# Cross steps of a fused attention block: another order of value groups, score groups, maxima, splits, seam and tail

## The diff under test

The maxima of the next step get other places in a cross step. Value group 5 of the step before is placed between the first two score groups. The turns of the normalised rows stand at the end of their steps, and what ScalarE and GpSimd do with them comes a step later. In the first phase the statistics are split in two, and the accumulation of step NS - 3 is done in its own step. GpSimd's splits of keys and values are reordered. In the tail the last output projection takes psO before psM, the table of the Gelu is loaded before the last outputs are copied, and the reciprocals go bank by bank. Cut to its core:

```diff
@@ -246,7 +246,7 @@
         ff = FeedForward(sem)
-        maxima_at = {"S1": 0, "V5": 1, "K1": 2, "V0": 3, "V1": 4, "S4": 5, "V2": 6, "S5": 7}
+        maxima_at = {"V5": 0, "S1": 1, "K1": 2, "V0": 3, "S4": 4, "V2": 5, "S5": 6, "V3": 7}
         assert sorted(maxima_at.values()) == list(range(f2.C)) and f2.G == 7
...
@@ -285,13 +285,13 @@
             ring_scores(step, 3)
-            if step in turned_at:
-                ring_of["turned", step] = len(ring)
-                ring.append(turned_at[step])
             ring_scores(step, 4)
...
             ring_scores(step, 6)
+            if step in turned_at:
+                ring_of["turned", step] = len(ring)
+                ring.append(turned_at[step])
 
...
@@ -853,37 +846,50 @@
                     project_o(f1, NS - 1, 1, 0)
                     project_o(f1, NS - 1, 1, 1)
                     project_k(f, 1, 0)
+                else:
+                    values_high(f, s - 1, 5)
+                    maxima("V5")
+                    values_low(f, s - 1, 5)
                 score_tiles(f, s, 1)
-                maxima("S1")
-                if s:
-                    values(f, s - 1, 5)
+                if s == 0:
                     maxima("V5")
+                else:
+                    maxima("S1")
                     values(f, s - 1, 6)
                 if more:
                     project_k(f, s + 1, 1)
                 if s == 0:
-                    maxima("V5")
+                    maxima("S1")
                 maxima("K1")
-                for g in range(2, 6):
-                    score_tiles(f, s, g)
-                    maxima("S%d" % g)
-                    if not more and g == 3:
-                        side_products(f, s)
-                    values_high(f, s, g - 2)
-                    if g < 4:
-                        maxima("V%d" % (g - 2))
-                    values_low(f, s, g - 2)
-                    if g >= 4:
-                        maxima("V%d" % (g - 2))
-                    if g == 3 and s in turned_at:
-                        ring_free(ring_of["turned", s])
-                        (prepare if s == 2 else ff_transpose)(*((f, 1) if s == 2 else (0,)), turn_bank(s))
+                score_tiles(f, s, 2)
+                values(f, s, 0)
+                maxima("V0")
+                score_tiles(f, s, 3)
+                if not more:
+                    side_products(f, s)
+                values(f, s, 1)
+                score_tiles(f, s, 4)
+                maxima("S4")
+                values_high(f, s, 2)
+                maxima("V2")
+                values_low(f, s, 2)
+                score_tiles(f, s, 5)
+                maxima("S5")
+                values_high(f, s, 3)
+                maxima("V3")
+                values_low(f, s, 3)
                 if s + 2 < NS:
                     project_k(f, s + 2, 0)
                 score_tiles(f, s, 6)
                 if more:
                     side_products(f, s)
                 values(f, s, 4)
+                if s in turned_at:
+                    ring_free(ring_of["turned", s])
+                    if s == 2:
+                        prepare(f, 1, turn_bank(s))
+                    else:
+                        ff_transpose(0, turn_bank(s))
 
             def ff_transpose(b, bank):
 
...
@@ -976,8 +982,9 @@
             ff_hidden(0, 0)
-            for hh, bank in enumerate((psM, psO)):
-                pe.wait_ge(f2.o_sum, NS + 1)
+            for hh, bank in enumerate((psO, psM)):
+                pe.wait_ge((f2.o_sb, f2.o_sum)[hh], NS + 1)
+                pe.wait_ge(f2.o_sum, NS + hh)
                 project_pair(f2, NS - 1, range(hh * NT, (hh + 1) * NT),
...
@@ -988,11 +995,11 @@
             ff_hidden(1, 0)
+            ff_hidden(1, 1)
             ff_out_first(2)
-            ff_hidden(1, 1)
-            ff_out_first(3)
             ff_hidden(1, 2)
             ff_hidden(1, 3)
+            ff_out_first(3)
             for k, t in ((0, 0), (1, 0), (0, 1), (1, 1), (2, 0), (2, 1), (3, 0), (3, 1)):
...
@@ -1142,17 +1149,16 @@
                 exps(f, s, 1)
+                if s == 3:
+                    prepare_high(f, 1, 1)
+                if s == PREPF + 3:
+                    ff_turned_high(0)
                 if more:
...
                     cross_divided(f, s - 1)
-                if s == 2:
-                    prepare(f, 1, 1, turn_bank(s))
-                    prepare_high(f, 1, 1)
-                elif s in turned_at:
-                    ff_turned(0, turn_bank(s))
                 exps(f, s, 4)
...
@@ -1162,12 +1168,19 @@
                     q_high(f, s + 2, slot(f, s + 2))
+                if s == 2:
+                    prepare(f, 1, 1, turn_bank(s))
+                elif s in turned_at:
+                    ff_turned(0, turn_bank(s))
 
...
                                      scale=gcol[2]).then_inc(ff.h_rdy, 1)
+
+            def ff_turned_high(b):
+
                 act.wait_ge(ff.h_rdy, b + 1)
...
@@ -1207,12 +1220,12 @@
                 cross_step(f2, s)
+            nc.scalar.activation(warm[:, :], cols[:, 0:1], ACT.Gelu)
             act.wait_ge(f2.av_done, f2.G * NS)
...
                 nc.scalar.activation(osb[0:CT + 1, c], psO[0:CT + 1, c], ACT.Copy).then_inc(f2.o_sb, 1)
-            nc.scalar.activation(warm[:, :], cols[:, 0:1], ACT.Gelu)
             for k in range(FFB):
...
@@ -1395,27 +1411,33 @@
                 early_maxima(s, "scores")
-                if s == TURNED:
-                    prepare_xn(f, 1)
+                if s == 1:
+                    prepare_stats(f, 1)
                 if s - 1 == TURNED:
                     prepare_low(f, 1, 1)
-                if s == NS - 1:
-                    self_reciprocal(f, s - 2)
-                elif s >= 2:
+                if s >= 2:
                     self_accumulate(f, s - 2)
...
                     max_rows(f, s + 1)
+                    if s == 1:
+                        prepare_moments(f, 1)
                     v_low(f, s + 1)
                 early_maxima(s, "values")
+                if s == PREP2:
+                    prepare_stats(f2, 0)
                 if s == PREP2 + 1:
...
                     q_low(f, s + 2, slot(f, s + 2))
+                if s == TURNED - 1:
+                    prepare_xn(f, 1)
+                if s == PREP2:
+                    prepare_moments(f2, 0)
                 if s == FIRSTQ:
...
@@ -1447,16 +1467,17 @@
                 maxima(2)
-                if more:
-                    key_low(f, s + 1, 1)
                 if s == 1:
...
                     ff_norm(0)
+                if more:
+                    key_low(f, s + 1, 1)
                 maxima(3)
...
                     prepare_stats(f, 1)
+                    prepare_moments(f, 1)
                 if s == PREPF:
...
@@ -1484,15 +1505,14 @@
                 ff_product(0, 0)
-                dve.wait_ge(f.op_ps, s + 2)
                 dve.wait_ge(f.ev_rdy, 2 * s)
-                for hh, bank in enumerate((psM, psO)):
-                    last = nc.vector.reciprocal(rec[:, hh, :], bank[:, 0:NT * (D + 1)].rearrange(
-                        "p (t d) -> p t d", t=NT)[:, :, D])
-                last.then_inc(f.rec_rdy, 1)
-                dve.wait_ge(f.rec_rdy, s + 1)
-                dve.wait_ge(f.add_done, 2 * s)
-                for hh, bank in enumerate((psM, psO)):
+                for hh, bank in enumerate((psO, psM)):
+                    dve.wait_ge(f.op_ps, s + 1 + hh)
+                    nc.vector.reciprocal(rec[:, hh, :], bank[:, 0:NT * (D + 1)].rearrange(
+                        "p (t d) -> p t d", t=NT)[:, :, D]).then_inc(f.rec_rdy, 1)
+                    dve.wait_ge(f.rec_rdy, s + 1 + hh)
+                    if hh == 0:
+                        dve.wait_ge(f.add_done, 2 * s)
                     for t in range(NT):
...
@@ -1595,7 +1616,6 @@
                 self_step(f1, s)
-            self_add(f1, NS - 3)
             early_maxima(NS, "products")
...
@@ -1825,31 +1846,29 @@
                     add_products(f, s - 2)
-                if s == PREPC:
-                    split_keys(f, 1, 0)
-                if s == PREPC + 1:
-                    split_keys(f, 1, 3)
                 cross_low(f, s, 0)
+                cross_low(f, s, 1)
                 if s == PREPC:
                     split_keys(f, 1, 1)
-                cross_low(f, s, 1)
                 if s + 2 < NS:
...
                 cross_low(f, s, 3)
-                if s == PREPC:
-                    split_keys(f, 1, 2)
                 cross_low(f, s, 4)
...
                     norm_factor(f, 1)
-                if s == 2:
+                    split_values(f, 1, 0)
+                if s == 3:
                     turned_low(f, 1, 1)
-                if s == PREPF + 2:
+                if s == PREPF + 3:
                     ff_turned_low(0)
                 if s < PREPC:
-                    split_values(f, 1, s)
+                    split_values(f, 1, s + 1)
                 if s == PREPC - 1:
```

(15 more changed lines are left out.)

## The program it belongs to

```python
h = _ln(x, g1, be1)
x = _attn(h, h, Wq1, Wk1, Wv1, Wo1, bo1) + x          # 16 heads of 64, 256 rows
h = _ln(x, g2, be2)
x = _attn(h, context, Wq2, Wk2, Wv2, Wo2, bo2) + x    # context: 1601 rows of 96
h = _ln(x, g3, be3)
y = h @ Wp + bp
a, gate = (y[..., :FF_HID], y[..., FF_HID:])
x = a * jax.nn.gelu(gate, approximate=False) @ W2 + b2 + x

def _attn(x, ctx, Wq, Wk, Wv, Wo, bo):
    ...
    sim = jnp.einsum('bihd,bjhd->bhij', q, k) * scale
    attn = jax.nn.softmax(sim, axis=-1)
    out = jnp.einsum('bhij,bjhd->bihd', attn, v).reshape(b, n, INNER)
    return out @ Wo + bo
```

## Baseline

| what | before |
| --- | --- |
| time, median of 3 runs | 481.09 us (478.77 to 481.48) |
| the profiled execution's own time | 480.85 us |
| its span, slowest core (core 5) | 478.8 us |
| spans of the 8 cores | 473.4 to 478.8 us |
| mean granted TensorE clock of the cores | 0.989 to 0.996 |
| TensorE matmuls busy | 458.7 us (96%) |
| TensorE weight loads busy | 392.2 us (82%) |
| VectorE, ScalarE, GpSimd busy | 334.2, 334.0, 332.2 us |
| share of TensorE in the chain that ended last | 68% |

### Profiler output for the unedited kernel

One profiled execution on the slowest core, in us unless ns is written; L12 is line 12 of the kernel. 1 busy time (PEld: TensorE's weight loads), 2 busy tenths in 40 slices (PEclk: granted clock), 3 DMA queues, 4 the chain that ended last, 5 costly groups with the idle time before them and its releaser, 6 DMA issues.

```text
span 478.8 us, 11948 instructions; the slowest of 8 cores (473.4 to 478.8 us)
## 1 busy us (share of the span) xinstructions
PE 458.7 (96%) x4738; PEld 392.2 (82%) x4738; DVE 334.2 (70%) x501; ACT 334.0 (70%) x485; POOL 332.2 (69%) x356
## 2 busy tenths in 40 slices
PE   8899999998899999999999999999999999999996
PEld 8799998886778878888888788888888878888775
DVE  3687777975667676877768677877768677776244
ACT  3478887772767677777767677777767687776862
POOL 4249888562777696968789996976778595855641
PEclk9899999997999999999999999999999999999999
DMA  7944003400000000000000000000000000000000
GB/s 186 188 104 76 1 1 80 109 3 0 1 1 1 1 1 2 2 2 1 3 1 1 1 1 3 2 1 1 1 1 1 1 2 1 2 2 1 1 1 23
DMA packets 15794, 9.80 MB, mean 20 GB/s; under 512 B 11260, under 2 KB 14460, under 8 KB 15740
## 3 DMA queue, kind: packets, MB, share of 16 engines
q1 hardware_dynamic: 15308, 8.90, 8.8%
q10 hardware_dynamic: 432, 0.14, 0.1%
HBM read 8.77 MB, written 0.26 MB: 19 GB/s over the span
## 4 chain that ended last, share of the span: by engine, by line
PE 68%; ACT 8%; DVE 7%; POOL 5%; issue 4%; POOLq 0%; DVEq 0%; ACTq 0%
PE psO L700 18%; PE psA L630 9%; PE psB L630 8%; PE psM L700 7%; PE psS L574 4%; DVE mx L1251 4%; ACT XF L1087 4%; ACT XH L1088 3%; PE psB L728 3%; PE psS L738 3%; POOL XL L1757 2%; PE psB L541 2%; PE psS L581 2%; PE psA L605 2%; PE psO L667 1%
## 5 line engine op out<-in xcount | busy, mean ns | idle before, releaser
L1757 POOL TENSOR_TENSOR XL<-XF,XH 124x1024 fp32r<-124x1024 f32 x64 | 153.2, 2402 | 38.1 <-ACT XH L1088 37.9
L1251 DVE TENSOR_REDUCE mx<-psS 128x2 f32<-128x804 f32 x125 | 124.3, 995 | 64.5 <-PE psS L574 63.1
L1087 ACT ACTIVATE XF<-psA 124x1024 f32<-124x1024 f32 (+1 forms) x57 | 55.1, 967 | 36.0 <-PE psA L630 31.0
L1087 ACT ACTIVATE XF<-psB 124x1024 f32<-124x1024 f32 (+1 forms) x55 | 53.0, 964 | 31.4 <-PE psB L630 26.9
L700 PE MATMUL psO<-XH,cvH 64*97 64x512 f32 x208 | 67.3, 396 | 0.7 <-DVE osb L1309 0.7
L700 PE MATMUL psM<-XH,cvH 60*97 60x512 f32 (+1 forms) x208 | 67.4, 397 | 0.0
L700 PE MATMUL psO<-XL,cvH 64*97 64x512 f32 x208 | 66.1, 391 | 0.3 <-POOL XL L1757 0.2
L700 PE MATMUL psM<-XL,cvH 60*97 60x512 f32 (+1 forms) x208 | 66.2, 391 | 0.0
L700 PE MATMUL psO<-XH,cvL 64*96 64x512 f32 x208 | 66.0, 391 | 0.0
L700 PE MATMUL psM<-XH,cvL 60*96 60x512 f32 (+1 forms) x208 | 66.0, 390 | 0.0
L1297 DVE TENSOR_TENSOR XL<-XF,XH 124x1024 fp32r<-124x1024 f32 (+1 forms) x48 | 58.1, 1212 | 11.0 <-ACT XH L1088 11.0
(11 more groups left out here) (253 smaller groups left out, 1263.0 us busy)
## 6 DMA issues: line engine op xcount, KB each, us to landing
c_in<-in_ctxN SPq DMA_DIRECT2D x2, 558.0 KB
wvo<-in_wo SPq DMA_DIRECT2D x1, 512.0 KB, 11.7
raw_a<-in_wo SPq DMA_DIRECT2D x2, 256.0 KB, 7.8
raw_b<-in_wqT SPq DMA_DIRECT2D x2, 256.0 KB, 5.4
raw_b<-in_wkT SPq DMA_DIRECT2D x4, 128.0 KB, 3.8
raw_b<-in_wkT SPq DMA_DIRECT2D x8, 64.0 KB, 3.2
wqk<-in_wp SPq DMA_DIRECT2D x1, 512.0 KB, 5.7
cA_in<-in_ctxT SPq DMA_DIRECT2D x2, 200.5 KB
```

The lines of the kernel that those rows point to most:

```text
L1087: nc.scalar.activation(group_of(XF[b], g), src, ACT.Exp).then_inc(f.exp_done, 1)
L1251: nc.vector.tensor_reduce(mx[:, :, :].rearrange("p (h t) c -> p h t c", h=2)[:, :, c % NT, c // NT], halves(max_bank(s, c))[:, :, 0:SW], A ...
L1757: nc.gpsimd.tensor_tensor(lo, full, f32(hi), ALU.subtract).then_inc(f.pp_rdy, 1)
```

## Timing with the edit

Run time went up by 0.62%.

| what | before | after |
| --- | --- | --- |
| median of 4 runs each | 480.76 us (478.77 to 481.48) | 483.37 us (483.2 to 483.92) |
| ratio to before | | 1.0062, 95% interval 1.0037 to 1.0086 |
| the profiled execution's own time | 480.85 us | 483.2 us |
| its span, slowest core | 478.8 us (core 5) | 481.1 us (core 1) |
| spans of the 8 cores | 473.4 to 478.8 us | 479.0 to 481.1 us |

The account below looks back on a forecast made before the run. TensorE, busy 96% of the span, was taken to bound the cross steps. Sum: 481.1 + 5 + 3 - 1 - 1.2 - 1 - 1 = 484.9 us; predicted 484.5 us, range 478.5 to 490.

Parts of the forecast that it names:

- Two pairs of maxima stand closer than the round trip through their shared bank: Cross steps: two pairs of maxima 1.11 us apart against a 1.45 us round trip; 0.36 us lost a step, +5 us.
- The later last maximum makes the max rows late for TensorE: Cross steps: max rows behind VectorE's subtraction of group 5, late by about 0.35 us a step; +5 us, counted at +3.
- Value group 5 between the score groups: Cross steps: the earlier value group 5 takes about 0.07 us a step off the wait of scores 2, -1 us.
- The seam gives 1.2 us and part of a half-clock stretch: Seam: 1.19 us of waiting for the accumulation saved, and part of the 114 to 118 us half-clock stretch, worth 1 us.
- The tail gives 1 us: End of the kernel: about 1 us of the 1.28 us table load is saved.
- The prediction's way to the other side: Stalls inside the steps hidden and the half-clock stretch gone on the slowest core, giving 478 us; faster was given 0.2.

## Review

### Why the prediction was right, and where its sizes were off

The change makes the kernel 0.6% slower (480.76 to 483.37 us), and the main cause is the new place of the chunk maxima in the cross steps. Two pairs of them now stand closer than the 1.45 us that one maximum needs from its matmul through VectorE's reduction to the next matmul, and TensorE stands still twice in a step. With only these places put back the changed kernel took 475.2 us, 8.2 us less; with only these places changed the old kernel took 489.4 us, 8.8 us more. The prediction gave 484.5 us.

- *Two pairs of maxima stand closer than the round trip through their shared bank, +5 us.* Right in mechanism and nearly in size. Two maxima cannot start closer than about 1.45 us, between them are 1.11 us of matmuls, and a gap of 0.33 us stands twice in each of the 14 steps from the second to the sixteenth turn. There the gaps ahead of maxima sum to 4.8 us before and 9.4 us after: 0.33 us a step, where 0.36 us was forecast. The term left out what comes behind a gap: the next matmul starts 0.29 us after the maximum in place of 0.18 us, 1.5 us more over the 14 steps.
- *The later last maximum makes the max rows late for TensorE, counted at +3 us.* The wait is there: 1.19 to 1.98 us from the turn (the transpose of the maxima) to the first matmul of the query, where it was 1.19 us, 2.1 us more in 12 steps. But it is not a separate fault that an exchange on VectorE would mend. With the max rows taken ahead of the subtraction of group 5 the wait vanished and the kernel took 484.8 us. The end of a step is a chain through VectorE and ScalarE (last maximum, max rows, keys, reciprocal, division, low part of the query) into the next step's first maximum. The subtraction, now behind the max rows, delayed the reciprocal to 2.85 us after the turn, and in 11 of the 14 steps the next step's first maximum came about 0.25 us late.
- *Value group 5 between the score groups takes 0.07 us a step off the wait of the third scores, -1 us.* The effect is there: the third scores start 0.41 us behind the maximum ahead of them, in place of 0.47 us on average. As a gain of the whole step it shows in part only: with the maxima put back, four plain steps take 21.12, 21.13, 21.17 and 21.34 us, against 21.2 us before.
- *Counted at nothing: the moved turns of the normalised rows and the moved normalisation.* The normalisation ahead of the keys on VectorE holds one score group for 1.0 us in each of two steps (the rows below are waits of the kernel after; before, no score group waits for the keys). With the maxima put back these two steps are still 1.1 us longer than before, the two steps with turns (transposes) of the normalised rows are 0.8 us shorter and the steps behind them 0.5 us longer. Together, all that is changed in the steps but the places of the maxima leaves the 14 steps 1.2 us above before.

```profile
PE psA L623 <- DVE K2L L1249: 1.0, 1, 1.0
...
PE psB L623 <- DVE K2L L1249: 1.0, 1, 1.0
```

- *The seam gives 1.2 us and part of a half-clock stretch, 2.2 us together.* This is the step that was most mis-sized. The seam fell by 3.4 us on core 5 (15.12 to 11.73 us), and with the accumulation moved alone the old kernel took 475.87 us, 4.8 us less. Of the 3.4 us the wait is 1.2 us, which leaves 2.2 us for the clock, where the prediction counted 1 us. A core that had the wait of 1.19 us but kept the full clock bears this out: its seam took 12.95 us, 1.2 us more than without the wait. The granted clock had been 0.50 for about 6.8 us on core 5, and the whole of that stretch went, not part of it; 0.75 us more of it came back in the first cross step. The prediction's way to the other side, 478 us, needed this stretch gone and the stalls in the steps hidden; only the first came. The Trainium skill, in "TensorE: Matmul & The Clock Gate", section "What's actually happening", says that the throttled clock is the default and that activity releases it. The traces agree in part: the clock fell behind windows of 1.42 and 1.32 busy us in 2 and stayed at 1.00 with 1.94 and 2.00, but on core 0 of the kernel after it also stayed at 1.00 through windows of 1.28 and 0.91. What decides between the two is not settled here.
- *The tail gives 1 us.* By the traces it was 0.7 us (36.7 to 36.0 us on core 5). It was not tried alone.
- *Counted at nothing: the self phase ahead of the seam.* It gave 2.0 us on core 5. From its first turn to its last it took 88.1 to 88.4 us before on the seven cores without an early fall of the clock, 87.0 to 87.6 us after on all 8, and still 88.0 to 88.2 us with the accumulation moved alone. So the other moves of the first phase are worth about 0.9 us. Core 5 took 89.3 us before, with a stretch of lower clock in its first 20 us (mean 0.93), which accounts for about 1.2 us.

On core 5, +8.3 us in the steps stood against -2.0 us in the self phase, -3.4 us at the seam and -0.7 us in the tail. The prediction had +7 us in the steps and -3.2 us outside them; measured were +8.3 and -6.1 us. Both sizes were too small, and as they have opposite signs the total came out close: that it lay 1.1 us from the measured time is in part luck.

The Trainium skill advises, in "Perfetto Trace Analysis", section "Matmuls", to let independent matmul groups rotate through different PSUM banks, so that reading one out overlaps the matmuls of the next. The maxima show what follows where one bank pair serves all: matmul and reduction alternate, 1.45 us a pair, and only other work between them hides it. At the seam, where the maxima take two bank pairs in turn, two of them start 0.51 us apart (110.52 and 111.03 us on core 5 before).

### What to carry to other kernels

Where several chunks share one buffer, measure the round trip once (start of the producer to the earliest next start, 1.45 us here) and check that every two neighbours in the new program order have at least that much other work between them; 0.33 us short twice in a step cost more than a well placed group gave. A reorder of a saturated engine also moves the end of the chain that another engine runs at the close of a step, and an exchange inside that chain only moved the wait. Edits at a seam deserve to be timed alone: moving one accumulation was worth 4.8 us, and in the bundle it was hidden under a loss of 9 us in the cross steps.

### What the runs showed of the hardware

Idle time of little over a microsecond at the seam (one wait of 1.2 us) was followed by a stretch at the 1.2 GHz level of TensorE on all 8 cores before the change. The stretch differs in length from core to core: about 3.4 us on cores 1, 3, 6 and 7 (mean clock between 104 and 126 us 0.92), about 6.8 us on cores 2, 4 and 5, and on core 0 (mean 0.80) 6.8 us and another of 3.4 us behind it. Without the wait the seam and the first cross step together were 2.7 to 5.6 us shorter on six cores, two to nearly five times the wait that the profile lists. The fall is not certain: with the same wait and only the maxima moved, one core of 8 kept the full clock. This is part of why the cores' spans spread over 5.4 us before and over 2.1 us after.

A gap ahead of a matmul is larger than the profile's idle time says, as that time counts from a modelled end: 0.33 us between starts showed as 0.15 us of wait. Distances from start to start show it in full.
